# Row-tiled edge network, type rows by DMA, and eleven picked source tiles per eight chunks

## The diff under test

The attributes of a pair of chunks are turned in one transpose of 128 columns instead of two of 64. Both matmuls of the edge network are row-tiled: `hidden` uses 32 rows of the array for a matmul and `edge_weights` 64 rows, with the results of neighbouring row groups in two PSUM banks, and the zero blocks of the weights are gone. The types are no longer spread by matmuls: each chunk's row of types is broadcast over partitions by four small DMAs, and `type_rows` reads it from SBUF. Layer 1 multiplies by the base weights once for four chunks, in 168 columns, instead of once for two in 84. The picked tiles go from four per four chunks to five in layer 0 (three for one pair, two for the other) and six in layer 1, so the pick matmuls have 384 or 256 columns instead of 256, and 27 and 26 tiles of 32 are gathered instead of 28. VectorE's products come in eight instructions of 256 elements instead of four of 512, and one buffer instead of two holds the one-hot of the targets. The sources of the picked tiles are loaded by pairs instead of all at once.

```diff
-PICK_T = TILES - 1
+PICK_FIRST = TILES - 2
+PICK_MAX = 3
+PICKS0 = (3, 2)
+PICKS1 = (3, 3)
...
+def picked_tiles(n, k):
+
+    return min(n, 2) if k % 2 == 0 else n - min(n, 2)
+
+
+def gathered_tiles(n, k):
+
+    here = picked_tiles(n, k)
+    return range(TILES - here) if k % 2 == 0 else range(here, TILES)
...
-        fc1_bd = sb("fc1_bd", [TILES * 8, TILES // 2, 128], FP32)
-        fc2_bd = sb("fc2_bd", [128, 256], FP32)
+        fc1_bd = sb("fc1_bd", [2 * TILES * 8, 2, 2 * HID], FP32)
+        fc2_two = sb("fc2_two", [2 * HID, FEAT], FP32)
...
+            def load_types(i, k, r, free=True):
+
+                types = [type_row[bass.ds(i, 1), 256 * n:256 * (n + 1)].rearrange("a e -> (a e)")
+                         .partition_broadcast(RELS) for n in range(K)]
+                if free:
+                    sp.wait_ge(typ1_done, chunks_done(i - GOT, r))
+                for n in range(K):
+                    sp.dma_start(typ_b[RELS * n:RELS * (n + 1), k, :], types[n]).then_inc(typ_in[k], 16)
...
             def gather_pass0(r):
...
-                        gather(p0, table0, q * GOT + k, k, PICK_T, r)
+                        gather(p0, table0, q * GOT + k, k, gathered_tiles(PICKS0[k // 2], k), r)
...
             def gather_pass1(r):
...
-                        gather(p1, table1, q * GOT + k, k, PICK_T, r)
+                        gather(p1, table1, q * GOT + k, k, gathered_tiles(PICKS1[k // 2], k), r)
...
-            def hidden(i, s, r, turned_chunk=None):
-                act.wait_ge(xT_done, chunks_done(i, r))
-                nc.scalar.activation(xT[:, s, :], psum[0:TILES * 8, 0, s * 128:(s + 1) * 128],
-                                     ACT.Copy).then_inc(xT_copied, 1)
+            def copy_xT(m, r):
+                act.wait_ge(xT_done, pairs_turned(m, r))
+                nc.scalar.activation(xT[:, :], psum[:, 0, 0:128], ACT.Copy).then_inc(xT_copied, 1)
+
+            def hidden(i, s, r, turned_chunk=None, pair=None):
+                if pair is not None:
+                    copy_xT(pair, r)
                 if turned_chunk is not None:
                     copy_sums0(*turned_chunk, r)
                 act.wait_ge(hid_done, chunks_done(i, r))
-                nc.scalar.activation(hid[:, s, :, :], psum[:, 1, :].rearrange("p (v e) -> p v e", e=128),
+                nc.scalar.activation(hid[:, s, :, :].rearrange("p (j u) e -> p j (u e)", j=2),
+                                     psum[:, HID_BANK:HID_BANK + 2, 0:256],
                                      ACT.Silu, scale=FC1_SCALE).then_inc(silu_done, 1)
+
...
-                w = psum[:, W_BANK:W_BANK + 2, :].rearrange("p b (t f) -> p (b t) f", f=128)
-                w = w.rearrange("p t (j u) -> p t j u", u=MUL)
+                w = psum[:, W_BANK:W_BANK + 2, :].rearrange("p b (h v f) -> p h b v f", h=H, f=128)
                 if pick:
-                    dve.wait_ge(p0.picked_in, picks(p0, m, r))
-
-                products = prod[:, s, :, :].rearrange("p t (j n u) -> p t j n u", j=2, u=MUL)
+                    dve.wait_ge(p0.picked_in, rows_in(pick[0], pick[1], r))
+
+                products = prod[:, s, :, :].rearrange("p (h b v) (j n u) -> p h b v j n u", h=H, b=2, j=2, u=MUL)
+                have = got[:, k, :, :].rearrange("p (h b v) f -> p h b v f", h=H, b=2)
                 for part, j in enumerate((0, 2, 2, 2)):
-                    o = products[:, :, :, part, :]
-                    v = got[:, k, :, MUL * part:MUL * (part + 1)].unsqueeze(2).broadcast_to([128, TILES, 2, MUL])
-                    last = nc.vector.tensor_tensor(o, w[:, :, j:j + 2, :], v, ALU.mult)
+                    for h in range(H):
+                        v = have[:, h, :, :, MUL * part:MUL * (part + 1)].unsqueeze(3).broadcast_to([128, 2, 2, 2, MUL])
+                        last = nc.vector.tensor_tensor(
+                            products[:, h, :, :, :, part, :],
+                            w[:, h, :, :, MUL * j:MUL * (j + 2)].rearrange("p b v (j u) -> p b v j u", u=MUL), v, ALU.mult)
                 last.then_inc(prod_done, 1)
...
-            def type_rows(i, s, r):
-
-                dve.wait_ge(typ_done, chunks_done(i, r))
-                nc.vector.tensor_scalar(typ1[:, s, :], psum[:, 2 * s, 0:H * 128], rel_id[:, :], None,
+            def type_rows(i, s, k, q, r):
+
+                dve.wait_ge(typ_in[k], 16 * K * quad_uses(k, q, r))
+                if not (isinstance(i, int) and i < 2):
+                    dve.wait_ge(cf_done, chunks_done(i - 2, r))
+                nc.vector.tensor_scalar(typ1[:, s, :], typ_b[:, k, :], rel_id[:, :], None,
                                         ALU.is_equal).then_inc(typ1_done, 1)
...
-            def turn_attributes(i, s, m, r, loads=1):
-
-                pe.wait_ge(ea8_in[s], ea_loads(s, m, r, loads))
+            def turn_pair(m, r, loads=1):
+
+                pe.wait_ge(ea8_in, pairs_in(m, r, loads))
                 pe.sem_inc(turn_turn, 1)
-                nc.tensor.transpose(psum[0:TILES * 8, 0, s * 128:(s + 1) * 128],
-                                    ea8_c[:, s, :, :].rearrange("p h c -> p (h c)"), ident[:, :]).then_inc(xT_done, 1)
-
-            def hidden(i, s, r):
-                pe.wait_ge(xT_copied, chunks_done(i, r))
-                for v in range(TILES // 2):
-                    last = nc.tensor.matmul(psum[:, 1, v * 128:(v + 1) * 128], fc1_bd[:, v, :], xT[:, s, :],
-                                            start=True, stop=True)
+                nc.tensor.transpose(psum[:, 0, 0:128], ea8_c[:, :, :, :].rearrange("p s h c -> p (s h c)"),
+                                    ident[:, :]).then_inc(xT_done, 1)
+
+            def hidden(i, s, m, r, first=False):
+                pe.wait_ge(xT_copied, pairs_turned(m, r))
+                if not first:
+                    pe.wait_ge(silu_done, chunks_done(i - 1, r))
+                for u in range(2):
+                    for j in range(2):
+                        rows_ = slice(64 * s + 32 * j, 64 * s + 32 * j + 32)
+                        last = nc.tensor.matmul(psum[:, HID_BANK + j, u * 128:(u + 1) * 128], fc1_bd[rows_, u, :],
+                                                xT[rows_, :], start=True, stop=True)
                 last.then_inc(hid_done, 1)
 
             def edge_weights(i, s, r, free):
@@ -1213,29 +1339,31 @@
                 if free:
                     pe.wait_ge(prod_done, chunks_done(i - 1, r))
                 for v in range(TILES // 2):
-                    last = nc.tensor.matmul(psum[:, W_BANK + v // 2, (v % 2) * 256:(v % 2 + 1) * 256],
-                                            hid[:, s, v, :], fc2_bd[:, :], start=True, stop=True)
+                    for b in range(2):
+                        rows_ = slice(HID * b, HID * (b + 1))
+                        last = nc.tensor.matmul(psum[:, W_BANK + b, v * FEAT:(v + 1) * FEAT], hid[rows_, s, v, :],
+                                                fc2_two[rows_, :], start=True, stop=True)
                 last.then_inc(w_done, 1)
 
...
                 first, end = PICK_HALVES[n]
                 for b in range(first, end):
                     for part in range(2):
                         last = nc.tensor.matmul(psum[:, bank, at:at + cols], table_16[:, b, part, :],
-                                                is_src[:, b, c:c + cols], start=(b == 0 and part == 0),
+                                                is_src[:, b, 0:cols], start=(b == 0 and part == 0),
...
                 edge_weights(0, 0, r, False)
-                hidden(1, 1, r)
-                turn_attributes(2, 0, 1, r)
-                hidden(2, 0, r)
+                hidden(1, 1, 0, r)
+                turn_pair(1, r)
+                hidden(2, 0, 1, r)
                 edge_weights(1, 1, r, True)
                 sums0(0, 0, r, False)
 
-                def even(m, picks=True):
...
-            def spread_types(i, s, k4, r):
-                pe.wait_ge(sel_ready, chunks_done(i, r))
-                for k in range(K):
-                    last = nc.tensor.matmul(psum[32 * k:32 * k + 32, 2 * s, 0:H * 128], sel_c[:, k4, :],
-                                            et_rows[:, k:CHUNK:K], start=True, stop=True)
-                last.then_inc(typ_done, 1)
-
             def coefficients(i, s, r, free=True):
                 pe.wait_ge(typ1_done, chunks_done(i, r))
...
                     for k in range(K):
                         t = h * K + k
-                        rows_ = got[:, k4, t, :] if t != PICK_T or last_chunk else picked[:, s, :]
-                        last = nc.tensor.matmul(psum[:, 4 + s, h * n:(h + 1) * n], rows_,
+                        last = nc.tensor.matmul(psum[:, 4 + s, h * n:(h + 1) * n], got[:, k4, t, :],
                                                 oc[:, s, t * n:(t + 1) * n], start=(k == 0), stop=(k == K - 1))
...
 
-            def turn_picked(m, r):
-
+            def turn_picked(m, n, r):
+
+                before = picks_before(p1, m, r)
```

(158 more changed lines are left out.)

314 lines of the change are left out of this document (168 added, 146 removed).

## The computation

```
# layer 0
h = silu(edge_scalars @ (fc_w1 / sqrt(8))) * SILU_NORM     # edges x 64
w = h @ (fc_w2 / sqrt(64))                                 # edges x 128 = w0 w1 w2 w3
se, ve = s[edge_src], v[edge_src]
mid_s0 = w0 * se * es
mid_s1 = w3 * einsum('eui,ei->eu', ve, ev) / sqrt(3)
mid_v0 = (w1 * se)[:, :, None] * ev[:, None, :]
mid_v1 = (w2 * es)[:, :, None] * ve
ns = segment_sum(concat(mid_s0, mid_s1), edge_dst) / 4
nv = segment_sum(concat(mid_v0, mid_v1), edge_dst) / 4
out = concat(ns @ lin2_s, nv @ lin2_v)
# layer 1
hsrc, coef = h[src], w_comp[etype]                         # coef: edges x 8
msg = sum over b of (hsrc @ weight[b]) * coef[:, b] * norm
out = relu(segment_sum(msg, dst) + bias)
```

## Baseline

| what | value |
|---|---|
| median of 3 runs | 1932.88 us (1932.34 to 1937.14) |
| profiled execution, its own time | 1934.05 us |
| span of its trace | 1932.2 us |
| busy over the span: TensorE, VectorE, ScalarE, GpSimd | 1692.3, 1095.3, 342.7, 1360.6 us |

### Its profile

How to read it: one execution, slowest core, us unless ns; L and a number is a source line. 1 busy time by engine, 2 the same in 40 slices (tenths; PEclk the granted TensorE clock), 3 DMA queues, 4 the chain that set the end, 5 groups by cost and what they waited for, 6 DMA issues and landing times.

```text
span 1932.2 us, 39504 instructions
## 1 busy us (share of the span) xinstructions
PE 1692.3 (88%) x13836; PEld 1447.6 (75%) x13836; DVE 1095.3 (57%) x1895; ACT 342.7 (18%) x1210; POOL 1360.6 (70%) x1454
## 2 busy tenths in 40 slices
PE   5899999999999999999966988889888988898885
PEld 4677777777777777777745877778777877787775
DVE  5666666656665665666455555555555555555552
ACT  6121221222121222222122111111111111111111
POOL 5777777676766767676726777777777777777773
PEclk8899999999999999999987989899899889999896
DMA  6222222222222222222212222112122112222212
GB/s 191 67 59 58 59 54 54 53 56 53 55 53 54 54 53 55 54 54 53 59 32 62 53 53 53 52 53 53 52 53 53 52 53 53 52 52 53 53 52 62
DMA packets 116439, 110.95 MB, mean 57 GB/s; under 512 B 79430, under 2 KB 93082, under 8 KB 116270
## 3 DMA queue, kind: packets, MB, share of 16 engines
q0 software_dynamic: 45568, 93.41, 18.4%
q1 hardware_dynamic: 70830, 17.01, 4.3%
HBM read 105.49 MB, written 4.83 MB: 57 GB/s over the span
## 4 chain that ended last, share of the span: by engine, by line
PE 35%; POOL 34%; issue 16%; DVE 8%; ACT 3%; DVEq 2%; DMA 1%; POOLq 0%; ACTq 0%; SPq 0%
POOL got L529 34%; PE psum L1233 13%; PE psum L1216 9%; DVE prod L988 6%; PE psum L1207 6%; PE psum L1248 3%; DVEq L936 2%; PE psum L1277 2%; ACT xT L681 1%; PE psum L1258 1%; ACT idx_c L619 1%; ACT got L711 1%; DMA got<-table,idx_c 0%; DMA table<-rows_out 0%; DMA xs<-in_x 0%
## 5 line engine op out<-in xcount | busy, mean ns | idle before, releaser
L529 POOL DMA_INDIRECT got<-table,idx_c x1424 | 1344.6, 944 | 537.5 <-issue 421.2
L1233 PE MATMUL psum<-is_src,table 125*128 125x256 f16 x4800 | 553.6, 274 | 9.2 <-DVE is_src L959 9.2
L1233 PEld LDWEIGHTS psum<-is_src,table 125*128 125x128 f16 x4800 | 468.4, 99 | 71.6 <-issue 9.5
L988 DVE TENSOR_TENSOR prod<-psum,got 128x512 f32<-128x512 f32 x404 | 250.9, 683 | 295.1 <-PE psum L1216 282.6
L1405 PE MATMUL psum<-oc,got 128*128 128x168 f32 x1416 | 273.3, 355 | 106.4 <-DMA got<-table,idx_c 106.4
L959 DVE TENSOR_TENSOR is_src<-psum,node_id 125x3328 f16<-125x3328 f16 x192 | 349.1, 1819 | 3.3
L1405 PEld LDWEIGHTS psum<-oc,got 128*128 128x128 f32 x1416 | 247.4, 224 | 116.8 <-issue 103.0
L1216 PE MATMUL psum<-fc_bd,hid 128*128 128x256 f32 x808 | 201.3, 394 | 1.1 <-DVE prod L988 0.7
L1248 PEld LDWEIGHTS psum<-prod,oc 128*64 128x64 f32 x1616 | 175.5, 138 | 34.7 <-issue 34.7
L1248 PE MATMUL psum<-prod,oc 128*64 128x128 f32 x1616 | 199.9, 277 | 0.6 <-ACT sums L635 0.6
L1250 PE MATMUL psum<-prod,oc 128*63 128x128 f32 x1616 | 199.8, 277 | 0.0
(11 more groups left out here) (110 smaller groups left out, 1238.4 us busy)
## 6 DMA issues: line engine op xcount, KB each, us to landing
got<-table,idx_c POOLq DMA_INDIRECT x1424
src_b<-src_row SPq DMA_DIRECT2D x1, 3232.0 KB, 12.2
ea_c<-in_edge_attr SPq DMA_DIRECT2D x100, 32.0 KB
ea_c<-in_edge_attr SPq DMA_DIRECT2D x101, 16.0 KB
xs<-in_x SPq DMA_DIRECT2D x5, 280.0 KB
table<-rows_out SPq DMA_DIRECT2D x5, 280.0 KB
table<-hn SPq DMA_DIRECT2D x5, 280.0 KB
out<-hn SPq DMA_DIRECT2D x5, 280.0 KB
```

The lines of the kernel that those rows point to most:

```text
L529: pool.indirect_dma_start(out=got[:, k, t, :], out_offset=None, in_=table, in_offset=bass.IndirectOffsetOnAxis(ap=idx_c[:, k, t:t + 1], ax ...
L988: last = nc.vector.tensor_tensor(o, w[:, :, j:j + 2, :], v, ALU.mult)
L1233: last = nc.tensor.matmul(psum[:, bank, at:at + cols], table_16[:, b, part, :], is_src[:, b, c:c + cols], start=(b == 0 and part == 0), st ...
```

## Measured

The kernel now needs 3.5% less time.

The changed kernel takes 1865.14 us (median of 4 runs, 1863.71 to 1865.57), the kernel before 1932.61 us: a ratio of 0.9647, with a 95% interval of 0.9635 to 0.9658. That is 67.5 us less. The profiled execution has a span of 1863.8 us.

The account below looks back on a forecast made before the run. Bounds before: TensorE in layer 0 (18.75 us a pair), gathers in layer 1 (17.5 us); after, TensorE in both, at 17.3 and 16.5 us. 1933 - 64 (layer 0) - 47 (layer 1) = 1822 us, range 1785 to 1865 us.

Parts of the forecast that it names:

- the pace of layer 1: Layer 1: TensorE comes to 16.5 us a pair, while 13 gathers make 16.2 us; before, gathers set 17.5 us.
- the unchanged start: Start of the kernel, ahead of the layers: it stays as before, with no time gained or lost.
- the saving in layer 0: Layer 0: 1.4 us saved in some 46 pairs, 64 us.
- Layer 0: TensorE sets the pace, and overlapping row groups shorten it: Layer 0: side-by-side row groups save about 2.6 us a pair; TensorE goes from 18.75 to about 17.3 us.
- The wider picks: Layer 0's pick matmuls: 320 columns on average instead of 256 add 1.35 us to 5.63 us.
- The fifth pick in layer 0: Layer 0: wider picks cost TensorE 1.35 us; 13.5 gathers need 16.9 us, just below TensorE's 17.3 us.
- Layer 1: 0.95 us less in a pair, 47 us in all: Layer 1: a pair falls from 17.5 us to TensorE's 16.5 us, 0.95 us saved in 50 pairs.
- The sum: Layer 1's TensorE: 15.3 us a pair, plus 2.7 picks, less 0.8 type matmuls and about 0.7 outputs: 16.5 us.
- Start and end stay: Outside the two layers: the kernel's start and end keep their times.
- The way to slower: Serial row groups cost layer 0 60 us; full TensorE at lowered clock or slowed gathers eat layer 1's gain: 1993 us; slower 0.09.

## Review

### Why the time fell, and by less than forecast

**The main cause.** The gain of 67.5 us comes from the row tiling of the edge weights in layer 0 and the two more picked tiles in layer 1, less a start that is 10.8 us longer. With the tiling of the edge weights alone undone, the kernel took 1927.94 us instead of 1865.14, and layer 0 took 994.1 us, 5.7 us more than before the change: its other changes together cost time. With four picks instead of six in layer 1, 1887.89 us. The forecast was 1822 us, a gain of 111, with a range of 1785 to 1865 us. The direction and the two places of the gain were right. The time came out at the upper edge of the range, because two steps were wrong, the pace of layer 1 and the unchanged start, and the saving in layer 0 was put too high.

**Layer 0: TensorE sets the pace, and overlapping row groups shorten it.** Both were right; the size was too large. The chunk's edge weights fell from 1.89 to 1.16 us and the hidden layer from 1.16 to 0.71 us: 2 x (0.73 + 0.45) = 2.4 us a pair, where 2.6 were forecast. The wider picks take 8.23 us in one pair and 5.57 us in the next in the chain of waits, on average 1.3 us more than before, as forecast. A pair went from 18.75 to 17.65 us, not to 17.3. The layer gave 55.9 us instead of 64, and 6.7 of them lie between its last gather and the first one of layer 1, for which the forecast had nothing; the pairs themselves gave 49.2 us.

**The fifth pick in layer 0.** The forecast charged it to TensorE and took the shorter gathers as room. With four picks in layer 0 the layer takes 932.7 us, with five 932.5: the pick is worth nothing, since without it the 14 gathers of 1.25 us, 17.5 us a pair, set nearly the same pace as TensorE does with it.

**Layer 1: 0.95 us less in a pair, 47 us in all.** This failed by half: the layer gave 23.2 us. The sum put TensorE's busy times together, 16.5 us a pair, and said nothing of the order in which they follow; it also asked of VectorE only whether it had room. TensorE, VectorE and TensorE are in one chain there: coefficients, then spread and one-hot of the sources, then picks. The one-hot grew from 1.89 to 2.76 us, and the outputs, 2.0 us of work that had stood in each pair between the coefficients and the picks, went to every second pair. In the others TensorE waits 2.3 us, and in about three of four cases the granted clock falls to 0.50 behind that wait, so that 26 matmuls take 6.1 us instead of 4.4. Four chunks take 34.14 us, where the gathers would allow 26 x 1.25 = 32.5 us. Where the clock did not fall behind the wait, four chunks took 32.91 us; so of the 1.6 us too much some 1.2 are the clock, about 31 us in the layer's 25 groups of four chunks (an estimate from these steps). Two runs show that the wait with the clock behind it is the cause: with the coefficients computed ahead of the second half of the picks the kernel took 1827.91 us, and with the outputs once for two chunks again 1831.05 us, at granted clocks of 0.99 and 1.00 in layer 1 instead of 0.96. So the rarer outputs, which the sum had as a gain of 0.7 us a pair, cost 34 us in this kernel; the one wait that they opened was dearer than the work that they saved.

The sum was also too high in itself. With the coefficients early, TensorE needed 30.31 us for four chunks, 15.2 us a pair and not 16.5, and layer 1 took 845.5 us, 63.4 us less than before the change, where 47 were forecast. The forecast had started from TensorE's busy time in the kernel before, 15.3 us a pair, which was measured at a granted clock of 0.93 and so holds stretches at the lower clock. The sums by target, for example, which it left as they were, took 254.6 us in 40 pairs there, 6.4 us a pair, and 192.1 us in 600 us, 5.2 us a pair, in the run with the coefficients early. How much of the difference is the clock was not measured by itself.

**Start and end stay.** The forecast left both as they were. That was wrong for the start: the first gather came 10.8 us later. The new stores of the picked sources and of the types went into SyncE's queue ahead of the last three stores of layer 0's table, and a store of the table then landed late. With the new stores behind the table the first gather started at 35.2 us instead of 45.7 and the kernel took 1856.98 us.

**The way to slower.** The forecast feared that the row groups run one after another; they did not, as 1.16 instead of 1.89 us for the same columns shows. It feared that the reads of the types from SBUF slow the gathers: a gather took 943 ns on average before and 944 after, in both layers. And it feared that a full TensorE at a lowered clock eats the gain of layer 1. That came in part: the clock did fall and took a good part of the gain, but behind a wait, and on average over 1100 to 1700 us it was 0.96 against 0.93 before.

**What stays open.** The tiling of the hidden layer, the turning by pairs and the types by DMA were not undone one by one; for them there are only the durations in the traces. Which of the new stores holds the table up was not separated, and what shortened the 6.7 us between the layers was not looked into.

### What to carry to other kernels

When several engines are close to the bound, add up the busy times of the slowest one, and then walk once through its order: an instruction that was off the bound may have been filling the time in which another engine prepares the next input. Taking that work away turns the time into a wait, and here a wait of 2.3 us on TensorE mostly cost 1.7 us more by the lower clock behind it (6.1 instead of 4.4 us for 26 matmuls). Put new transfers behind the ones that the first large stage waits for, and change how much work goes to each of two engines only where the one relieved sets the pace.

### What the runs showed of the hardware

A stop of TensorE of only 2.26 us, behind steady work at a granted clock of 1.00, was followed by 0.50 in the stretch after it. Of the 22 picks behind such a stop between 1085 and 1810 us, 17 took 5.8 to 6.1 us for 26 matmuls; behind the stop at 1459.7 us and four others they took 4.40 us.

Matmuls on neighbouring groups of 64 rows, in two PSUM banks, overlapped in fp32: 16 instructions of 128 columns took 1.16 us, where 8 of 256 columns on the full array had taken 1.89.
